# Block numbers loaded a turn ahead in two scatter loops, and a lookup loop that reads bfloat16 slot rows

## The diff under test

Two things. First, a class `BlocksAhead` keeps block numbers from one turn to the next: in the two scatter loops the load for the next batch stands behind the scatter products of this one, ahead of the `keep_busy` products. It does so in the first three of the four turns of an iteration; the first turn of each iteration loads its own numbers as before. Second, the lookup loop reads its two broadcast rows per slot from the bfloat16 table `slot_rows` in place of the byte table `slot_byte_rows`; the buffer is four halves of the one-hot area in place of two, so that a batch takes 2,048 bytes on each partition in place of 1,024. The relational scatter loop reads bytes (`drow8`) before and after.

```diff
+        class BlocksAhead:
+
+            def __init__(self, lag):
+                self.lag, self.held = lag, None
+
+            def of(self, t):
+                held = self.held if t.s + self.lag > 0 else None
+                self.held = None
+                return held or blocks_of(nc.tensor, PE, t)
+
+            def load_next(self, t):
+                ahead = Batch(t.r, t.s + 1, t.of)
+                if t.s + self.lag < 3 and ahead.real():
+                    self.held = blocks_of(nc.tensor, PE, ahead)
...
-        srow = oh[:, 0:2].rearrange("p a b d -> p (a b d)").bitcast(U8).rearrange("p (s w c) -> p s w c", s=4, w=2)
+        srow = oh[:, :, :, :].rearrange("p a b d -> p (a b d)").bitcast(BF16).rearrange("p (s w c) -> p s w c", s=4, w=2)
...
             def lookup_rows_in(t):
                 if t.late(4):
                     act.wait_ge(ql["onehotT"], t.n - 3)
-                act.dma_start(srow[:, t.s4], slotrow8[:, bass.ds(t.k * B, B), :].rearrange("w t s -> w (t s)").unsqueeze(0)
+                act.dma_start(srow[:, t.s4], slotrow[:, bass.ds(t.k * B, B), :].rearrange("w t s -> w (t s)").unsqueeze(0)
                               .to_broadcast([P, 2, B * P])).then_inc(srin[t.s4], 16)
...
+            att_blocks, typed_blocks = BlocksAhead(8), BlocksAhead(6)
...
-                blocks = blocks_of(pe, PE, t)
+                blocks = att_blocks.of(t)
                 for j in range(B):
                     ins = M.matmul(psf[:, bass.ds(blocks[j] * D, D)], oh[:, t.s4, j, :],
                                    staying(t.k)[:, j, :] if stays else ring[:, t.s4, j, 0:D], start=False, stop=False)
                 ins.then_inc(qa["sums"], 1)
+                att_blocks.load_next(t)
                 keep_busy(2, 368)
...
-                blocks = blocks_of(pe, PE, t)
+                blocks = typed_blocks.of(t)
                 for j in range(B):
                     M.matmul(psf[:, bass.ds(blocks[j] * D, D)], oh[:, t.s4, j, :], msg[:, t.s4, j, 0:D], start=False, stop=False)
                     ins = M.matmul(psf[:, bass.ds(blocks[j] * NHEAD + NPAD, NHEAD)], oh[:, t.s4, j, :], msg[:, t.s4, j, D:W2N],
                                    start=False, stop=False)
                 ins.then_inc(qt["sums"], 1)
+                typed_blocks.load_next(t)
                 keep_busy(5, 176)
```

## The program it belongs to

```python
# second network: relational attention (5 edge types)
for r in range(5):
    e = (x @ WQ[r])[dst] @ a_q + (x @ WK[r])[src] @ a_k
    e = where(e >= 0, e, 0.2 * e)
    e_m = where(edge_type == r, e, -1e30)
    e_exp = exp(e_m - segment_max(e_m, dst)[dst])
    attn = e_exp / (segment_sum(e_exp, dst)[dst] + 1e-10)
    h += segment_sum(where(edge_type == r, (x @ WV[r])[src] * attn, 0), dst)
return elu(h)

# third network: typed transformer (8 heads), its last step
ex  = exp(scores - segment_max(scores, dst)[dst])
den = segment_sum(ex, dst)
agg = segment_sum(V[src] * ex / (den[dst] + 1e-10), dst)
```

## The kernel as it stood

| | |
|---|---|
| median of 3 runs | 4722.01 us (4713.43 to 4728.32) |
| profiled execution | 4720.9 us, span 4719.2 us |
| busy in the whole span: TensorE / VectorE / GpSimd / ScalarE | 3031.3 / 2728.5 / 2811.9 / 719.9 us |
| lookup loop, 2352 to 2558 us of the span, first 52 us: TensorE / VectorE busy | 49.27 / 42.17 us |
| relational scatter loop, 2771 to 2940 us: TensorE / VectorE / GpSimd busy | 128.79 / 107.58 / 129.69 us |
| last 36 batches of it, 2940 to 3016 us: TensorE / GpSimd busy | 67.46 / 37.43 us |
| typed scatter loop, 3690 to 4000 us: TensorE / VectorE busy | 278.39 / 202.75 us |
| TensorE idle before the scatter products, relational / typed loop | 113.9 us in 194 waits (weight loads and products together) / 83.5 us in 168 waits, nearly all "issue" |

### One profiled run, no edit

One profiled execution on the slowest core, in us unless ns is written; L12 is line 12 of the kernel. 1 busy time (PEld: TensorE's weight loads), 2 busy tenths in 40 slices (PEclk: granted clock), 3 DMA queues, 4 the chain that ended last, 5 costly groups with the idle time before them and its releaser, 6 DMA issues.

```text
span 4719.2 us, 84827 instructions
## 1 busy us (share of the span) xinstructions
PE 3031.3 (64%) x20660; PEld 2625.6 (56%) x20661; DVE 2728.5 (58%) x8099; ACT 719.9 (15%) x1742; POOL 2811.9 (60%) x2911
## 2 busy tenths in 40 slices
PE   0000088887677767777575547777777888667776
PEld 0000078886567656676453336556666788566665
DVE  5200078886444444444699966646666666655554
ACT  1000022222111111111121035510000000411111
POOL 2777767774777747777147777237777000077773
PEclk9999999997555565555698579875555899878887
DMA  6333355554322232222265256376667443033333
GB/s 227 77 94 78 77 152 160 158 160 83 102 78 80 79 62 80 78 79 79 36 186 140 86 170 174 57 211 185 186 186 171 124 128 106 15 92 92 91 92 52
DMA packets 620485, 538.16 MB, mean 114 GB/s; under 512 B 234870, under 2 KB 517075, under 8 KB 620243
## 3 DMA queue, kind: packets, MB, share of 16 engines
q0 software_dynamic: 99328, 211.51, 18.8%
q1 hardware_dynamic: 380306, 223.96, 16.4%
q10 hardware_dynamic: 140736, 101.37, 7.6%
HBM read 394.47 MB, written 142.07 MB: 114 GB/s over the span
## 4 chain that ended last, share of the span: by engine, by line
POOL 39%; issue 20%; PE 18%; DVE 9%; DMA 9%; SPq 1%; DVEq 1%; ACT 1%; PEldq 0%; POOLq 0%; ACTq 0%; PEld 0%
POOL ring L823 29%; POOL arena L853 6%; POOL slot_records L809 5%; PE ps L2320 3%; PE ps L2155 3%; DMA arena<-in_edge_attr 3%; PE ps L2180 2%; DMA ring<-table_gine,idx 1%; DMA arena<-table_keys_values,idx 1%; DVE arena L869 1%; DVE msg L1213 1%; DMA slot_values<-arena 1%; PE ps L2321 1%; DMA slot_records<-arena,slotr 1%; DVE oh L869 1%
## 5 line engine op out<-in xcount | busy, mean ns | idle before, releaser
L823 POOL DMA_INDIRECT ring<-table_gine,idx x1248 | 1177.8, 944 | 495.6 <-issue 373.6
L823 POOL DMA_INDIRECT ring<-table_msg,idx x416 | 395.7, 951 | 605.3 <-DMA table_msg<-arena 478.9
L869 DVE TENSOR_TENSOR mraw<-ps,ring 128x512 f32<-128x512 f32 x416 | 287.5, 691 | 703.2 <-DMA ring<-table_gine,idx 477.1
L2005 PE MATMUL ps<-oh,msg 128*128 128x128 f32 x1664 | 421.5, 433 | 274.5 <-DVE HA L869 191.1
L869 DVE TENSOR_TENSOR HA<-HA,ps 128x128 f32 (+1 forms) x1664 | 476.2, 286 | 181.2 <-DVE HA L869 146.1
L1972 PE MATMUL ps<-wt,ear 65*128 65x128 f32 x2496 | 514.3, 374 | 90.5 <-DVE mraw L869 73.7
L853 POOL DMA_INDIRECT arena<-table_keys_values,idx x416 | 395.9, 952 | 268.4 <-DVEq L189 141.9
L2005 PEld LDWEIGHTS ps<-oh,msg 128*128 128x128 f32 x1664 | 362.8, 321 | 332.9 <-DVE HA L869 304.0
L1972 PEld LDWEIGHTS ps<-wt,ear 65*128 65x128 f32 x2496 | 476.2, 283 | 110.5 <-DVE mraw L869 76.6
L809 POOL DMA_INDIRECT slot_records<-arena,slotr x400 | 385.7, 964 | 207.8 <-issue 120.7
L844 POOL DMA_INDIRECT HA<-table_rel,idx x320 | 356.3, 1113 | 234.7 <-DMA table_rel<-arena 137.5
(11 more groups left out here) (394 smaller groups left out, 6247.4 us busy)
## 6 DMA issues: line engine op xcount, KB each, us to landing
ear<-edge_attr_T SPq DMA_DIRECT2D x312, 128.0 KB
ear<-slot_rows ACTq DMA_DIRECT2D x208, 128.0 KB
slot_values<-arena SPq DMA_DIRECT2D x104, 256.0 KB, 3.4
ring<-slot_values SPq DMA_DIRECT2D x104, 256.0 KB, 3.0
slot_records<-msg SPq DMA_DIRECT2D x32, 650.0 KB, 11.6
arena<-slot_records SPq DMA_DIRECT2D x104, 200.0 KB, 2.8
edge_attr_T<-arena ACTq DMA_DIRECT2D x104, 192.0 KB
ring<-table_gine,idx POOLq DMA_INDIRECT x1248
```

Of the source, the lines that this page charges most:

```text
L823: pool.indirect_dma_start(out=ring[:, k % 4, j, 0:width], out_offset=None, in_=table[:, :], in_offset=bass.IndirectOffsetOnAxis(ap=idx[:, ...
L869: return V.tensor_tensor(o, x, y, op)
L2005: ins = M.matmul(ps[:, 4 + t.s4, j * P:(j + 1) * P], msg[:, t.s4, j, 0:D], oh[:, t.s4, j, :], start=True, stop=True)
```

## On the chip

The kernel now needs 0.61% more time.

With the change the kernel took 4754.96 us (median); the ratio to the kernel before, run beside it, is 1.0061 (95% interval 1.0045 to 1.0077). It is slower by about 29 us (0.0061 x 4722), where 16 us less had been forecast. One of the five executions took 10573.84 us at a granted clock of 0.262 in place of 0.76, and the ratios leave such slow executions out. The profiled execution has a span of 4742.8 us, 23.6 more than the one before.

What follows compares the result with a forecast made beforehand. VectorE was taken to set the lookup loop's pace, with TensorE nearly full in its first 24 turns. Compare -17, DMA +3 and loads -2 gave about -16 us: 4706 us, 8 times in 10 within 4680 to 4722.

Steps and rivals of the forecast that it cites:

- The faster compare: Lookup loop: VectorE's one-hot compare falls from 0.753 us to 0.48 or at most 0.63; 10 to 22 us gained.
- The price of the bytes: Lookup loop: doubled row bytes take the queue from 24.9% to about 50% of the DMA engines; 3 us lost.
- the first 24 turns: Lookup loop: TensorE is busy 49.27 of 52.00 us there, so only the other 80 turns gain.
- the strongest way to the other side: Lookup loop: rows saturate the DMA engines, gathers slip past 23 us of slack, the loop waits for rows; 4738 us.
- The loads of block numbers: Both scatter loops: the moved load stays in PE's sequencer, so the 0.47 us gap moves; 0 to 5 us gained, 2 mid.
- The cap: Relational part: GpSimd's gathers end at 2988.4, about 23 us before the last sums, so no larger gain without them.

## Afterwards

### Why the prediction was wrong

**Main cause.** The bfloat16 rows double what the lookup loop's broadcasts move, and the DMA engines, which also carry the gathers of value rows and their stores, come near their limit: busy 0.87 of the time in place of 0.63. VectorE then waits 42.1 us for its rows in place of 5.6, more than the 27.8 us that its compare gets shorter (486 ns in place of 753, 104 times). The lookup loop takes 226.3 us in place of 205.7. The rows alone, without the early loads, make the kernel slower by a ratio of 1.0045 (1.0029 to 1.0062), about 21 of the 29 us. With the same compare, but only one of the two rows sent, the waits were 5.8 us, the loop 192.1 us and the kernel faster (0.9966). With both rows sent, but the gathers held back until the loop had ended (one run), the waits were 3.8 us in the last 56 turns, where with the rows alone they were 19.0 us in the last 59. Both halves of the cause, the bytes and the sharing, are thus shown. TensorE's granted clock was also a little lower in the loop (0.95 in place of 1.00 over 103 us); what that cost was not separated.

**The faster compare.** The prediction put the compare of 1,024 bfloat16 at 0.48 us or up to 0.63 us, from one of 512 elements at 0.315 us; it took 0.486 us. The Trainium skill, on the page VectorE: DVE Perf Modes (What auto-detection actually checks), says that the engine takes a faster mode when every tensor is 16 bits wide and read in steps of one; the two forms of one instruction here, 753 ns from bytes and 486 ns from bfloat16, agree. A gain of 10 to 22 us was expected from it, with 17 in the sum. Where the rows cost nothing more it gave 14 us (205.7 - 192.1), so this term was right, near its lower end: at 1.78 us a turn VectorE no longer sets the pace alone.

**The price of the bytes: the step that failed.** The prediction put the rows' queue at 50% of the DMA engines on top of 38% for the others, and both were nearly exact (48.4%, and 25.1 + 13.4). It then charged 3 us for that, a number that nothing in its rows gave. The true term is 34 us: the loop took 226.4 us with both rows sent and 192.1 with one. The share had been summed rightly and read wrongly: at a mean of 0.87 VectorE had to wait ahead of 56 of its 104 compares. Nor did the first 24 turns stay as they were, as the prediction had it; they took 58.7 us in place of 52.1. The prediction did name saturation as the strongest way to the other side, at 4738 us, and it is what happened, without the part that was to delay GpSimd: its last gather of the relational part still started at 2981.8 us, 58 us ahead of the end of the scatter loop that uses it.

**The loads of block numbers: right in kind, wrong in sign.** The prediction held that TensorE's sequencer is occupied through the whole turn, so that a load put elsewhere moves the gap and does not remove it. That is nearly so: with the scatter products' loads left out altogether in three of four turns the kernel was faster by 1.0% (ratio 0.9904), while with the loads moved behind the lookups it took as long as before (1.0000, 0.999 to 1.001). But it counted 0 to 5 us gained, and loading ahead alone lost 10 us (1.0021, 1.0009 to 1.0033). What was missed in the relational scatter loop is what stands between the two places. The load was put ahead of the lookups, so they come later in the turn; VectorE takes them up later, and it must have done so before the lookups of the second and the fourth turn may start. The second turn has a load ahead of its own to fill the time and took nearly as long as before (2.43 us, 2.40 before). The fourth has none, so the sequencer stands still for 0.5 us in place of 0.1, and an iteration of four turns takes 10.27 us in place of 9.78. With the load behind the lookups it took 9.82 us.

In the typed scatter loop this mechanism is not shown. It took 324.7 us in place of 319.2, but only 0.07 us more in each later iteration (12.42 in place of 12.35), some 1.5 us in all, and 12.41 us with the load behind the lookups too. The other 4 us lie in its first iteration, which ran at a granted clock of 0.50 throughout (19.0 us), where before the clock was back at 1.00 after 10 us (14.8 us). Without any early load that first iteration took 13.4 us in one profile (with the bfloat16 rows alone) and 19.0 us in another (with the loads left out), so it varies without the change; whether the change bears on it stays open.

**The other bounds.** The prediction took GpSimd's gathers, which end at 2988.4 us before the change, to cap the gain of the relational part at 23 us, the distance to the last scatter products. Those start at 3015.4 us, 27 us later. The cap never came into play, since there was no gain.

### What to carry to other kernels

A faster compute instruction that needs wider data is paid for in the transfer: add up the DMA shares of everything that runs beside it, and do not take loads as free because the sum stays below 1. Here waits for rows were 6 us at a mean share of 0.63 to 0.65 and 42 us at 0.87. The time that an instruction loses is an upper bound of the gain; here half of it was left even with the transfer's price taken away, because the next engine was close behind. A register load can't be hidden by moving it inside a sequencer that has hardly any idle time; moved in front of work that another engine waits for, it cost more than where it was. And before a longer loop is put down to a change, look at the granted clock of its first microseconds.

### What the runs showed of the hardware

- The rows' packets took 60.5 ns in the mean at 1,024 bytes and 28.6 ns at 512 on one DMA engine: the time went with the bytes, and the larger packet was no cheaper by the byte. With all queues together the loop moved 226 GB/s at a share of 0.87.
- A load of four block numbers into TensorE's registers holds its sequencer for 0.33 us. Left out, it gave back 0.26 us in the relational loop.
- The first iteration of the typed loop took 19.0 us with TensorE's clock granted at 0.50 throughout, and 14.8 us where it came up to 1.00 after 10 us.
